# A GRU with a ternary projection: the state's load on another queue, and one product of zeros instead of four

### Which function is being tuned?

```python
def cell(h, x):
    gi = x @ W_ih + b_ih
    gh = h @ W_hh + b_hh
    i_r, i_z, i_n = jnp.split(gi, 3, axis=-1)
    h_r, h_z, h_n = jnp.split(gh, 3, axis=-1)
    r = jax.nn.sigmoid(i_r + h_r)
    z = jax.nn.sigmoid(i_z + h_z)
    n = jnp.tanh(i_n + r * h_n)
    h_new = (1.0 - z) * n + z * h
    return (h_new, h_new)
_, hs = jax.lax.scan(cell, initial_state, xs)      # 32 steps
...
scale = jnp.mean(jnp.abs(weight))
w_t = jnp.clip(jnp.round(weight / (scale + EPS)), -1.0, 1.0)
w_ste = weight + jax.lax.stop_gradient(w_t * scale - weight)
y = x + jnp.einsum('bsi,oi->bso', hs, w_ste) + bias
```

### Which lines change?

The state's load goes out on ScalarE's queue, between the biases and the second half of `wi`, instead of on SyncE's queue between the first halves of `wi` and `wh`. The product of zeros ahead of the biases' spreading is gone, and behind it there is one instead of three.

```diff
-WARM = 3
+WARM = 1
...
             load_x(0, 0)
             sp.dma_start(wi[:, 0].rearrange("p j n -> p (j n)"), w_ih[:, 0, :]).then_inc(s_wi[0], 16)
-            sp.dma_start(h_init[:, :], h0).then_inc(s_h0, 16)
             sp.dma_start(wh[:, 0].rearrange("p j n -> p (j n)"), w_hh[:, 0, :]).then_inc(s_wh[0], 16)
...
             act.dma_start(bias_row[:, :], gate_biases.rearrange("j a n -> a (j n)")).then_inc(s_bias, 16)
+            act.dma_start(h_init[:, :], h0).then_inc(s_h0, 16)
             act.dma_start(wi[:, 1].rearrange("p j n -> p (j n)"), w_ih[:, 1, :]).then_inc(s_wi[1], 16)
...
                 for k in range(GATES):
                     if (i, k) != BIAS_BANK:
                         set_flags(gates[:, k, :])
-            keep_warm()
             pe.wait_ge(s_const, 2)
             pe.wait_ge(s_bias, 16)
             spread_biases()
             for _ in range(WARM):
                 keep_warm()
             input_product(0, 0, 0)
```

### What does the profiler show before the change?

One profiled execution on the slowest core, in us unless ns is written; L12 is line 12 of the kernel. 1 busy time (PEld: TensorE's weight loads), 2 busy tenths in 40 slices (PEclk: granted clock), 3 DMA queues, 4 the chain that ended last, 5 costly groups with the idle time before them and its releaser, 6 DMA issues.

```text
span 81.9 us, 5173 instructions
## 1 busy us (share of the span) xinstructions
PE 67.6 (83%) x2136; PEld 46.2 (56%) x2136; DVE 61.4 (75%) x319; ACT 38.0 (46%) x172; POOL 0.2 (0%) x4
## 2 busy tenths in 40 slices
PE   4999978969976997799967997799779978977640
PEld 4845756645554665576555665566556655654510
DVE  2026579999988789878985798889888887849760
ACT  0600574555465456555462456544644465434600
POOL 0000000000000000000000000000000000000000
PEclk9999999999999999999999999999999999999999
DMA  0899502200052006000420005000610020200202
GB/s 21 249 383 292 172 0 66 71 0 12 12 141 84 8 0 175 26 8 0 117 88 0 0 19 174 0 0 2 191 64 8 0 69 11 65 0 8 64 14 63
DMA packets 4991, 5.46 MB, mean 67 GB/s; under 512 B 1037, under 2 KB 4205, under 8 KB 4974
## 3 DMA queue, kind: packets, MB, share of 16 engines
q1 hardware_dynamic: 4540, 4.29, 18.4%
q10 hardware_dynamic: 434, 0.92, 3.1%
HBM read 4.17 MB, written 1.05 MB: 64 GB/s over the span
## 4 chain that ended last, share of the span: by engine, by line
PE 55%; DVE 32%; issue 5%; ACT 4%
PE ps_gates L283 24%; PE ps_in L283 13%; DVE n_pre L434 10%; PE ps_y L320 9%; DVE states L448 8%; DVE addends L441 6%; ACT inputs L242 4%; PE ps_gates L333 4%; DVE hT L451 3%; PE ps_y L374 3%; DVE inputs L416 2%; PE ps_gates L367 1%; DVE wt L481 1%; DVE w_delta L478 1%; DVE w_ternary L473 1%
## 5 line engine op out<-in xcount | busy, mean ns | idle before, releaser
L283 PE MATMUL ps_gates<-wh,hT 128*32 128x64 f32 x992 | 21.3, 224 | 8.5 <-DVE hT L451 8.2
L283 PE MATMUL ps_in<-wi,x_in 128*32 128x192 f32 x496 | 27.1, 327 | 0.9 <-issue 0.9
L283 PEld LDWEIGHTS ps_gates<-wh,hT 128*32 128x32 f32 x992 | 16.2, 109 | 19.0 <-DVE hT L451 17.3
L434 DVE TENSOR_TENSOR_SCAN n_pre<-ps_gates,inputs 128x64 f32<-128x64 f32 x64 | 15.0, 277 | 9.4 <-ACT inputs L242 8.3
L242 ACT ACTIVATE inputs<-ps_gates 128x64 f32<-128x64 f32 x32 | 7.5, 233 | 25.0 <-PE ps_gates L283 25.0
L283 PEld LDWEIGHTS ps_in<-wi,x_in 128*32 128x32 f32 x496 | 14.5, 110 | 3.7 <-issue 1.8
L448 DVE TENSOR_TENSOR_SCAN states<-factors,addends 128x64 f32<-128x64 f32 x64 | 15.2, 279 | 0.0
L247 ACT ACTIVATE addends<-n_pre 128x32 f32<-128x32 f32 x64 | 13.2, 233 | 0.6 <-DVE n_pre L434 0.4
L283 PE MATMUL ps_gates<-wh_z,hT 128*32 128x64 f32 x496 | 13.0, 219 | 0.5 <-issue 0.5
L235 ACT ACTIVATE ps_gates<-inputs 128x192 f32<-128x192 f32 x32 | 10.8, 338 | 4.1 <-DVE inputs L416 4.1
L416 DVE TENSOR_TENSOR inputs<-ps_in,gate_bias 128x192 f32<-128x192 f32 x31 | 10.6, 341 | 1.4 <-PE ps_in L283 1.4
(11 more groups left out here) (45 smaller groups left out, 22.1 us busy)
## 6 DMA issues: line engine op xcount, KB each, us to landing
x_in<-xT SPq DMA_DIRECT2D x8, 128.0 KB, 2.6
x_res<-x_rows SPq DMA_DIRECT2D x8, 128.0 KB, 2.3
y_rows<-y SPq DMA_DIRECT2D x7, 128.0 KB
wi<-w_ih SPq DMA_DIRECT2D x1, 384.0 KB, 4.5
wi<-w_ih ACTq DMA_DIRECT2D x1, 384.0 KB, 4.7
wh<-w_hh ACTq DMA_DIRECT2D x1, 256.0 KB, 5.5
wh<-w_hh SPq DMA_DIRECT2D x1, 256.0 KB, 6.1
wh_z<-w_hz ACTq DMA_DIRECT2D x1, 256.0 KB, 6.3
```

What stands on the lines that cost most here:

```text
L283: done = pe.matmul(bank[j * B:(j + 1) * B, :], stationary, w[:, j, c0:c1], start=start, stop=stop, tile_position=(0, j * B), skip_group_ch ...
L434: dve.tensor_tensor_scan(n_pre[:, half, :].rearrange("p e k -> p (e k)"), ps_gates[s % 2][:, GATES - 1, c * BW:(c + 1) * BW], inputs[:, s ...
```

### How long did it take before?

| what | value |
|---|---|
| time, median of 3 runs | 83.64 us (83.62 to 86.41) |
| the profiled execution | 83.77 us, its span 81.9 us |
| granted clock of TensorE, whole span | 1.0 |
| busy: PE, DVE, ACT | 67.6, 61.4, 38.0 us |
| issue of the state's load on SyncE's queue | from 1.67 us, 0.43 us long |
| issue of the first half of `wh` on SyncE's queue | at 2.15 us |
| issue of the z weights on ScalarE's queue, time to landing | at 2.19 us, 6.3 us |
| traffic from 3.69 to 6.90 us | 382 to 392 GB/s |
| x's first product, ended on the chain | 7.79 us |
| first recurrent product | begins at 8.81 us |

### Did it help?

Slower: a run takes 1.6% more time than it did.

| what | before | after |
|---|---|---|
| median of 4 runs each, side by side | 84.87 us (83.62 to 86.41) | 84.92 us (84.73 to 85.16) |
| ratio of the compared runs, 95% interval | 1 | 1.0156 [1.0112, 1.0201] |
| profiled execution, its span | 83.77 us, 81.9 us | 84.73 us, 82.7 us |
| x's first product, begin and end on the chain | 7.00, 7.79 us | 6.28, 7.75 us |
| sigmoid of z of the first step | 9.77 us | 10.99 us |

The account below looks back on a forecast made before the run. TensorE's chain before the first recurrent step was taken as the bound, with the weights bounding next: x's product ends 0.9 us earlier, recurrent weights leave 0.7 us, 83.64 - 0.7 = 82.95 us, range 82.4 to 83.9 us.

Parts of the forecast that it names:

- the products of zeros as work to be saved: TensorE's chain before the first recurrent step: taking out three products of zeros removes 0.85 + 2 x 0.50 = 1.85 us.
- x's products at their old 0.79 us: x's first product: one half from 5.8 us, the other from about 6.4 us, ending near 6.85 instead of 7.79 us.
- the spreading of the biases with the one product of zeros left: TensorE ahead of x's product: begins near 3.7 us at the slower pace, ends at 5.3 to 5.8 us.
- the strongest way to a slower end: TensorE stays slow through both x products and the first steps: about 0.7 us more each, 84.4 us; no separate chance.
- the moved load delay the second half of x's weights: Before x's product: the state's load delays that half by its issue, 0.43 us at most, from near 6.02 to about 6.4 us.
- the recurrent weights take some of the gain back: First recurrent product: would start at 8.0 us, but z weights land near 8.5 us; of 0.9 us, 0.7 us is left.
- the predicted 0.7 us: Whole kernel: gain expected to be left of 0.9 us at x's product after the recurrent weights take some back.
- the forecast 1.2 us: Start of x's first product on TensorE: from 5.8 us instead of 7.00 us.
- the recurrence carried the shift of its start along: Recurrent steps: run unchanged from their start, so what is won at the start is won at the end.

Follow-up runs that it names:

- a second comparison: Changed kernel, unchanged, four further runs (83.79 to 85.37 us, median 84.20 us) against the kernel before's four quick runs of 83.62 to 84.05 us: ratio 1.0026 [0.9948, 1.0105].

### Why was the prediction wrong?

- The forecast was 82.95 us, with a range of 82.4 to 83.9 us; 84.92 us was measured. The main cause is TensorE's clock, which rose to full later: at 10.47 us in the profiled execution of the changed kernel and at 4.91 us in that of the kernel before. So x's two products took 1.48 and 1.44 us instead of 0.79 us each, and with the flags (the zeros written over the gates' PSUM banks) and the first recurrent product behind them that is 1.94 us lost against 0.72 us won. The transfers were in time for all of these pieces.
- The step that failed: the prediction counted the products of zeros as work to be saved and took x's products at their old 0.79 us. It took the spreading of the biases with the one product of zeros left at 1.6 to 2.1 us, where they took 2.58 us, so that x's product began at 6.28 us and not at 5.8 us. TensorE's slow pace was named as the strongest way to a slower end, with its sign in the trace: a product of zeros took 0.85 us ahead of the spreading and 0.50 us behind it, so the pace had risen between them, during the work that the change takes away or moves. Its price there, about 0.7 us for each of x's products, was right (0.69 and 0.65 us), and its time of 84.4 us was 0.5 us short; but it was given no chance of its own, and the range ended at 83.9 us, below it.
- The slow pace is the lower of TensorE's two levels of granted clock, 1.2 and 2.4 GHz. The views print a granted clock of 1.00 from 1.2 to 12 us for both kernels, which the prediction took at its word; but the trace's record of the clock has no entry ahead of the rise, and there 1.00 is only what the view prints. In each of the ten profiles the first entry, between 4.30 and 10.61 us, falls where the durations become short. Where the record has 0.50, in two profiles in which TensorE had waited for weights, x's second product took 1.44 us on the chain, as in the changed kernel ahead of its first entry. The Trainium skill, TensorE: Matmul & The Clock Gate, section "Seeing it yourself", warns that the clock's events in a trace can be unreliable; in these ten profiles they agree with the durations.
- The moment at which the clock rises is no fixed property of the program. The kernel before, unchanged, took 83.77 us with the rise at 4.91 us and 87.53 us with the rise at 10.61 us; four of its runs together were 1.037 [1.027, 1.047] times as long as four others. With only the state's load moved, and the same sequence of products, the rise came at 9.05 us. The Trainium skill, TensorE: Matmul & The Clock Gate, section "What's actually happening", says that the same kernel changes over after a different number of products from run to run; the rises at 4.91, 9.05 and 10.61 us in one and the same sequence of products agree. A forecast of 82.95 us with a range of 1.5 us was narrower than what one program does by itself (83.12 to 87.53 us in 41 runs).
- What the change takes away, as far as a few executions show, is the chance of an early rise. Two of the ten profiles had 27 products of zeros added ahead of everything. Among the other eight, a rise before 5 us was seen in two of the four in which a product of zeros stood between the flags and the biases' spreading (4.42 and 4.91 us, but also 9.05 and 10.61 us), and in none of the four in which it did not (8.46, 9.47, 10.47 and 10.52 us). With three products of zeros behind the spreading and none ahead, as many behind it as in the kernel before, none of ten runs came under 84.5 us; 12 of 26 runs of the kernel before beside them did. These counts point to the product's place rather than to the number behind it; that the place decides, and why it should, is not shown.
- Where the rise is late in both, the change wins: the executions with the rise at 10.47 and at 10.61 us took 84.73 us changed and 87.53 us before. Of these 2.8 us, 1.42 us are there at the first step's sigmoid of z (10.99 against 12.41 us), since each product of zeros that is left out would have run at the slow pace; the rest came later, in the recurrence, and was not explained. This is why the result depends on which runs are compared: the ratio is 1.0156 [1.0112, 1.0201] against runs of 83.6 us, close to the profiled execution of 83.77 us with its early rise, and 1.0026 [0.9948, 1.0105] in a second comparison. Whether the change is slower or faster on average stays open.
- Two terms for the transfers were mis-sized as well. The prediction let the moved load delay the second half of x's weights by 0.43 us at most, to 6.4 us; that half landed at 6.81 us instead of 6.02 us in the profiled execution, and between 6.6 and 7.3 us in others with the load in that place. In the measured outcome this cost nothing, since the slow first half of x's product covered it, and with the load moved alone the time did not change (1.0003 [0.9948, 1.0058]). And it let the recurrent weights take some of the gain back, with the first half landing at 7.8 to 8.25 us; it landed at 6.27 us.
- What an early rise would have won was tried once. With 27 products of zeros ahead of everything, so that the clock was full when the prologue began, the changed kernel waited 1.35 us for the first half of x's weights and 1.04 us for the second. Between these waits the granted clock fell to 0.50, and the first step's sigmoid of z came 2.5 us later than in the kernel before with the same products ahead. In this pair the predicted 0.7 us was not there at the fast pace either.
- What held: x's first product began earlier, by 0.72 us, though not by the forecast 1.2 us, and the recurrence carried the shift of its start along, at 1.17 to 1.26 us for 26 steps.

### What carries over to other kernels?

Products of zeros in a prologue are not only work to be saved: before one is taken out, look whether the same instruction is shorter behind it than ahead of it, and count what the real products would cost at the longer duration. A granted clock of 1.00 that a view prints at the start of a trace said nothing here until the record of the clock had its first entry; compare the durations of like instructions. Where TensorE would otherwise wait for data, the products of zeros may also keep the pace from falling: in the two profiles in which it idled for 1.31 and 1.35 us ahead of x's product the clock fell to 0.50, and x's second product took 1.51 instead of 0.86 us, while in the other eight the clock did not fall before the recurrence was over. And if one program's runs spread by 4%, as here, compare many executions of both kernels and read the pace in each trace before a difference of 1.5% is put down to the change.

### What was not expected of the hardware?

One sequence of products showed the rise of TensorE's clock at 4.91, 9.05 and 10.61 us in three executions, and 27 products of zeros at the head of a kernel showed it at 4.30 and at 6.01 us. After an idle stretch of 1.31 us the granted clock was 0.50 from 7.83 to 11.24 us, and after one of 1.35 us, with another of 1.04 us behind it, from 19.66 to 26.49 us. And where 32 KB went out in front of 384 KB on one queue, while the recurrent weights went out earlier on the other, the 384 KB landed 0.6 to 1.7 us later, where the issue of the 32 KB took 0.37 us; which of the two changes delayed them was not separated.
